# Adding the bias rows at the end of each step of the second attention

## The diff under test

The bias products of a step move from the step's beginning to the place between the late maxima and the side item. The first score product now starts the accumulation, and the bias products end it. The signal that frees both exponentials of a step (`qk_done`) is given once, by two, after the last bias product; before, each `scores` gave it for its own tile. The wait for the banks (`exp_done`) moves into `scores`, one for each of the two tiles.

```diff
@@ -712,12 +712,6 @@
                 a = n % 2
                 if J == 0:
                     await_item(pe, NUMBER[("mrow", u)])
-                    if qb == 0:
-                        await_item(pe, NUMBER[("q", n, 3)])
-                        await_item(pe, NUMBER[("v", n, 3)])
-                        pe.wait_ge(ldt[n % 2], 80 * (n // 2 + 1))
-                if s >= 2:
-                    pe.wait_ge(exp_done, s)
                 q0 = QW * qb
                 for side in (1, 0):
                     for odd in range(2):
@@ -726,9 +720,10 @@
                         for h in range(2):
                             row = 64 * odd + 32 * h
                             if c0 < c1:
-                                nc.tensor.matmul(ps[:, 2 * odd + h, c0:c1], BK[row:row + 32, a, side, J // 2, :],
-                                                 BQ[row:row + 32, q0 + c0:q0 + c1], start=side == 1 or r == 0,
-                                                 stop=False, skip_group_check=True, tile_position=(row, 0))
+                                last = nc.tensor.matmul(ps[:, 2 * odd + h, c0:c1], BK[row:row + 32, a, side, J // 2, :],
+                                                        BQ[row:row + 32, q0 + c0:q0 + c1], start=False, stop=True,
+                                                        skip_group_check=True, tile_position=(row, 0))
+                last.then_inc(qk_done, 2)
 
             def scores(s):
 
@@ -742,23 +737,28 @@
                 on_diag = 0 <= J - TPQ * qb < TPQ
                 S = [ps[:, 2 * (s % 2) + h, :] for h in range(2)]
                 hd = [slice(64 * h, 64 * h + 64) for h in range(2)]
+                if J == 0 and qb == 0:
+                    await_item(pe, NUMBER[("q", n, 3)])
+                    await_item(pe, NUMBER[("v", n, 3)])
+                    pe.wait_ge(ldt[n % 2], 80 * (n // 2 + 1))
+                if s >= 2:
+                    pe.wait_ge(exp_done, s - 1)
                 for h in range(2):
                     nc.tensor.matmul(S[h], HI[hd[h], a, 1, key], HI[hd[h], a, 0, qs],
-                                     start=False, stop=False, skip_group_check=True)
+                                     start=True, stop=False, skip_group_check=True)
                 for h in range(2):
                     nc.tensor.matmul(S[h], HI[hd[h], a, 1, key], LO[hd[h], a, 0, qs],
                                      start=False, stop=False, skip_group_check=True)
                 for h in range(2):
-                    last = nc.tensor.matmul(S[h], LO[hd[h], a, 1, key], HI[hd[h], a, 0, qs],
-                                            start=False, stop=not on_diag, skip_group_check=True)
+                    nc.tensor.matmul(S[h], LO[hd[h], a, 1, key], HI[hd[h], a, 0, qs],
+                                     start=False, stop=False, skip_group_check=True)
                 if on_diag:
                     for part in range(2):
                         for half in range(2):
                             for h in range(2):
-                                last = nc.tensor.matmul(S[h][:, r * P:r * P + P], relu_w[hd[h], half, :],
-                                                        diag[hd[h], a, half, part, :], start=False,
-                                                        stop=part == 1 and half == 1, skip_group_check=True)
-                last.then_inc(qk_done, 1)
+                                nc.tensor.matmul(S[h][:, r * P:r * P + P], relu_w[hd[h], half, :],
+                                                 diag[hd[h], a, half, part, :], start=False, stop=False,
+                                                 skip_group_check=True)
 
             def values(s):
 
@@ -787,13 +787,13 @@
             pe.wait_ge(ldwo, 16)
             for K in range(NS // 2):
                 s = 2 * K
-                biases(s)
                 if early_pair(K) is not None:
                     maxima(early_pair(K))
                 scores(s)
                 scores(s + 1)
                 if late_pair(K) is not None:
                     maxima(late_pair(K))
+                biases(s)
                 if side_item(K):
                     item(side_item(K))
                 if K:
```

## What the kernel has to compute

```python
xn = layer_norm(x, ln_gamma, ln_beta)
q, k, v = heads(xn @ Wq), heads(xn @ Wk), heads(xn @ Wv)   # 16 heads of 64
att = jnp.einsum('bhid,bhjd->bhij', q, k) / DIM_HEAD ** 0.5
att = att + alibi_bias(S, N_HEADS)[None]     # -slope[h] * |i - j|
p = jax.nn.softmax(att, axis=-1)
out = jnp.einsum('bhij,bhjd->bhid', p, v)
...
return out.transpose(0, 2, 1, 3).reshape(B, S, INNER) @ Wo
```

## Baseline

| what | value |
|---|---|
| median time | 1473.94 us (1472.67 to 1475.21, 2 runs) |
| profiled execution, its own time | 1485.43 us |
| its span | 1483.7 us, granted TensorE clock 0.954 on average |
| TensorE matmuls (PE) busy | 1396.3 us, 94% of the span |
| VectorE (DVE) busy | 1136.6 us, 77% |
| GpSimd (POOL) busy | 971.2 us, 65% |
| ScalarE (ACT) busy | 746.7 us, 50% |
| PE's share of the chain that ended last | 78% |
| PE waits for another engine, from 400 to 1420 us | 0.3 us, once |

### Profiler output for the unedited kernel

How to read it: one execution, slowest core, us unless ns; L and a number is a source line. 1 busy time by engine, 2 the same in 40 slices (tenths; PEclk the granted TensorE clock), 3 DMA queues, 4 the chain that set the end, 5 groups by cost and what they waited for, 6 DMA issues and landing times.

```text
span 1483.7 us, 30817 instructions
## 1 busy us (share of the span) xinstructions
PE 1396.3 (94%) x11948; PEld 596.3 (40%) x11948; DVE 1136.6 (77%) x3142; ACT 746.7 (50%) x1029; POOL 971.2 (65%) x447
## 2 busy tenths in 40 slices
PE   4898765999999999999999999999999999999996
PEld 3787642333333333333333333333333333333334
DVE  7344357888888888888888888888888888888755
ACT  5333442555555555555555555555555555544553
POOL 5011000577877787778777877787778777888860
PEclk9679675999999999999999999999999999999999
DMA  5000000000000000000000000000000000000000
GB/s 163 1 2 2 0 1 1 1 9 9 9 18 10 8 9 18 9 9 9 18 9 9 9 17 9 8 9 18 9 8 9 18 9 9 24 8 8 9 8 29
DMA packets 39265, 20.09 MB, mean 14 GB/s; under 512 B 27600, under 2 KB 34640, under 8 KB 38992
## 3 DMA queue, kind: packets, MB, share of 16 engines
q1 hardware_dynamic: 39120, 18.11, 4.7%
HBM read 16.79 MB, written 1.18 MB: 12 GB/s over the span
## 4 chain that ended last, share of the span: by engine, by line
PE 78%; DVE 7%; ACT 2%; POOL 2%; issue 1%; POOLq 0%; DVEq 0%
PE ps L770 27%; PE ps L646 9%; PE ps L746 7%; PE ps L752 7%; PE ps L749 7%; PE ps L729 5%; DVE junk L1348 3%; PE ps L662 3%; PE ps L689 2%; PE ps L704 2%; PE ps L758 2%; PE ps L671 2%; POOL acc_all L1576 2%; DVE arena L1423 2%; PE ps L678 1%
## 5 line engine op out<-in xcount | busy, mean ns | idle before, releaser
L1576 POOL TENSOR_TENSOR acc_all<-acc_all,big 128x1024 f32<-128x1024 f32 x316 | 745.7, 2360 | 90.8 <-ACT big L1063 54.7
L1348 DVE CUSTOM_DVE_ANT_0 junk<-ps,dist 128x512 f16<-128x512 f32 x1024 | 665.0, 687 | 172.7 <-PE ps L646 172.7
L1063 ACT ACTIVATE big<-ps 128x1024 f32<-128x1024 f32 x512 | 496.5, 1021 | 526.1 <-PE ps L752 382.1
L772 PE MATMUL ps<-big,arena 128*64 128x512 f32 x1024 | 485.1, 596 | 0.0
L770 PE MATMUL ps<-big,arena 128*64 128x512 f32 x1024 | 485.1, 596 | 0.0
L1423 DVE TENSOR_REDUCE arena<-big 128x64 f32<-128x256 f32 x512 | 278.6, 597 | 6.7 <-POOL acc_all L1565 6.7
L1572 POOL TENSOR_TENSOR acc_all<-big 128x1024 f32<-128x1024 f32 x32 | 75.6, 2361 | 245.3 <-ACT big L1063 245.3
L770 PEld LDWEIGHTS ps<-big,arena 128*64 128x64 f32 x1024 | 130.6, 137 | 216.4 <-issue 154.2
L646 PE MATMUL ps<-arena 64*128 64x512 f16 x1024 | 201.3, 389 | 16.4 <-DVE mx L1348 14.8
L746 PE MATMUL ps<-arena 64*128 64x512 f16 x1024 | 194.9, 377 | 0.0
L749 PE MATMUL ps<-arena 64*128 64x512 f16 x1024 | 194.6, 377 | 0.0
(11 more groups left out here) (188 smaller groups left out, 1391.1 us busy)
## 6 DMA issues: line engine op xcount, KB each, us to landing
acc_all<-rec_row SPq DMA_DIRECT2D x62, 128.0 KB, 2.9
BK<-in_bk SPq DMA_DIRECT2D x32, 52.0 KB
acc_all<-in_w SPq DMA_DIRECT2D x1, 1536.0 KB, 7.7
x<-in_x SPq DMA_DIRECT2D x4, 256.0 KB, 3.4
diag<-in_diag SPq DMA_DIRECT2D x8, 128.0 KB
out<-x SPq DMA_DIRECT2D x4, 256.0 KB, 2.3
dist<-in_dist SPq DMA_DIRECT2D x1, 992.0 KB, 4.8
den_c<-acc_all SPq DMA_DIRECT2D x62, 2.0 KB, 2.0
```

Source lines behind the costliest of these rows:

```text
L772: nc.tensor.matmul(PV[64:128, :], V1[:, a, J, 64:128], PS[:, place(s), 1, :], start=J == 0, stop=J == NT - 1).then_inc(pv_done, 1)
L1063: nc.scalar.activation(PS[:, place(s), :, :], ps[:, b:b + 2, :], ACT.Exp).then_inc(exp_done, 1)
L1348: nc.vector.tensor_tensor_reduce(out=junk[:, g % MXB, :], in0=ps[:, 5 + g % MXB, :], in1=dist[:, c0:c0 + 512], scale=1.0, scalar=-3.0e38, ...
L1576: nc.gpsimd.tensor_tensor(accP[:, u % 2, :, :], accP[:, u % 2, :, :], PS[:, place(s), :, :], ALU.add).then_inc(sum_pool, 1)
```

## Measured

Slower: a run takes 0.73% more time than it did.

The changed kernel takes 1487.49 us (median of 35 runs, 1482.38 to 1507.58); the kernel before, run beside it, 1475.79 us (34 runs, 1470.05 to 1491.87). The ratio is 1.0073, with a 95% interval of 1.0053 to 1.0093: 0.7% slower, some 11 us. The profiled execution has a span of 1491.7 us at a mean granted TensorE clock of 0.957.

A forecast was written before the change was run, and what follows sets the result against it. The prediction took TensorE to bound the second attention. Stalls behind q and k of near 2.6 us a pair, 18 us over seven pairs, less 2 or 3 us back, gave 1488 us, range 1470 to 1502.

The forecast's parts named there:

- the stall behind q: Second attention, late maxima after a q side item: TensorE stalls some 0.7 us, 0.3 on the diagonal; four pieces a pair.
- Nothing to first order on TensorE itself: Second attention: products unchanged, bias block 0.33 us wherever it stands, tile-shape changes still three per step, so nothing happens.
- The forecast chain: From late maxima's end through bias, signal, exponentials, copies, VectorE's part and reduction: 5.1 us for q, 4.5 for k.
- The stall behind k: Second attention, late maxima after a k side item: TensorE stalls 0.1 or 0.2 us; four pieces a pair.
- What comes back: A short wait at the side item may vanish, giving 2 or 3 us back.
- The sum: Stalls of near 2.6 us a pair over seven pairs, 18 us in all, less 2 or 3 us back: 1488 us.

## Looking back

### Why the prediction was right in its direction and where its terms were off

The main cause is the one forecast: with the bias products last, both exponentials of a step start after the late maxima (0.76 us after their start, where the first used to start 0.45 us before it). ScalarE's two copies of a piece of q come after both exponentials, so they end later; VectorE needs them before it goes on to the next early reduction; and TensorE's next late maxima need that reduction's bank. In the changed kernel TensorE waits there 18 times between 400 and 1420 us, and a step with a piece of q takes 5.24 or 5.25 us from its late maxima to the next, where it took 4.64 or 4.65 (5.09 ahead of diagonal tiles). With the changed TensorE program kept and only the two q copies moved between the two exponentials, all q steps went back to 4.64 to 4.66 us (5.10 ahead of diagonal tiles) and the time to 1474.2 us, 0.9982 of the kernel before. So the stall behind q is shown to be the loss, about 1.95 us a pair and 13.4 us in the whole trace.

- **Nothing to first order on TensorE itself: right while there are maxima to make.** The products are the same, and so is the price of going from one block to the next. Before, last value product to bias 0.52 us, bias to early maxima 0.33, late maxima to side item 0.31; after, last value product to early maxima 0.52, late maxima to bias 0.31, bias to side item 0.33: 1.16 us both times.
- **The stall behind q: right in kind, too large.** A stall of 0.7 us at each piece of q was forecast and 0.60 measured; ahead of diagonal tiles 0.3 was forecast and 0.16 measured. The forecast chain, counted from the start of one late maxima to the next, is 5.34 us, and the trace shows 5.24. The two copies were put at 1.18 us and took that (750.01 to 751.19 us in the trace). The exponentials hold the copies back for 1.82 us, not 1.94, and VectorE's part takes 0.64 us with its signal, not 0.73; the way from the late maxima's start to the exponentials is 0.76 us, not 0.64. (The prediction let the late maxima end 0.21 us after their start, where the profile gives them 0.38 us. Chain and TensorE's own way were both counted from that point, so the stall doesn't depend on it.)
- **The stall behind k: wrong.** 0.1 to 0.2 us at each piece of k was forecast, and none came. The changed kernel's k steps take 4.65 us, as before. The chain through one copy was put at 4.75 us by the same links and takes 4.65, so it ends just when TensorE arrives: the reduction that frees the bank starts 0.83 us before the late maxima there, against 0.84 us in a q step, where TensorE waits for it. With the kernel before kept and its exponentials held back until the side item's products were done, some 0.4 us later than in the changed kernel, a k step became 5.09 us: 0.39 us of the growth is the bias block's wait for the second exponential, and at the late maxima there is 0.05 us more for the chain through the copy.
- **What comes back: too small.** 2 or 3 us were forecast from a shorter wait at the side item; about 0.62 us a pair came, and 3.7 us in the whole trace, in which the very first step is 0.84 us longer. The side item used to follow the late maxima at once and at times waited for VectorE's second early reduction; the bias block now stands in that gap. Steps with reciprocals between the reductions gained 0.15 and 0.17 us, the last two steps of a unit 0.05 to 0.09 in three of a pair's four units.
- **A term that the sum didn't have.** From the last late maxima to the program's end the changed kernel takes 91.46 us and the kernel before 89.10, 2.4 us more. (The mean granted clock there is 0.99 in the changed kernel and 1.00 in the kernel before. The kernel before with its exponentials held back until the late maxima are done has 0.99 there too and took 89.45 us, so 2.0 us are left at the same clock.) With the q copies of the changed kernel moved between the exponentials it stays at 91.45 us, so it goes with TensorE's new order and not with the copies. In the last unit TensorE waits for GpSimd's sums for 1.4 us in place of 0.3; what the rest is stays open.
- **The sum: near, in part by luck.** 18 us of stall less 2 or 3 was forecast, which made 1488 us from 1473.94, 14.1 us more. The traces show 13.4 less 3.7 between the first and the last late maxima of the steps, 2.4 us behind them and 0.45 before them: from the first maxima product to the end 1270.97 us against 1258.41, 12.6 us more. Measured in whole runs it is 11.7 us between the medians, 10.8 by the ratio (1.0053 to 1.0093, so 7.8 to 13.7 us). Both terms of the sum were off to the same side and the missing one to the other, and the kernel before came out at 1475.79 us in 34 runs where the forecast had 1473.94 from two; that 1488 stands within 1 us of 1487.49 owes much to this.

### What to carry to other kernels

When a signal moves later on a saturated engine's program, follow everything that stands behind it in the other engines' queues, not just its direct reader: here the exponentials had time to spare, and the copies queued behind them did not. Count the loop from one use of a shared buffer to the next on each engine, and compare it with the period of the busy engine; 0.6 us over the period cost 0.6 us each time, and a chain that just fits costs nothing. The cure for such a wait can be an exchange of two instructions on an engine that is half idle.

### What the runs showed that was not expected

- The bias block at the front of a step asked for both exponentials of the step before, a wait that nothing in the profile before showed because it had always been met. Once the exponentials came later, it cost 0.26 us in every step without a side item.
- Steps of one kind repeat within 0.03 us in the six middle pairs of a run, so differences of 0.05 us a step can be read from two traces, while whole runs of one kernel differ by over 1%. In the five traces of this case most of that scatter lies ahead of the second attention: its first maxima product starts 209.8 to 226.0 us into the program, after a mean granted clock of 0.86 to 0.78, and from 400 to 1420 us the granted clock is 1.00 in all five.
- Behind the last late maxima the new order costs 2.0 to 2.4 us that no step of a middle pair shows; 1.1 us of it are longer waits of TensorE for GpSimd's sums in the last unit.
